# Deformable convolution: sampling weights handled four tiles and one tap at a time instead of two tiles and all taps at a time

### What is the reference?

```python
off = offset.reshape(B, K2, 2, Ho, Wo)          # K2 = 9 taps, from a first convolution
py = base_y[None] + off[:, :, 0]
px = base_x[None] + off[:, :, 1]
sampled = _bilinear_gather(x, py, px)           # [B, C, K2, 16, 16], zero outside
return jnp.einsum('bckhw,ock->bohw', sampled, w_flat)
...
x = x + _L0_conv_ref(_gn(x), L0_conv_w_off, L0_conv_b_off, L0_conv_w)
```

### What was edited?

One tap of four tiles per step.

Each of two passes (two images, that is four tiles) goes through the nine taps; a step is one tap with two halves of the image and two images. VectorE and GpSimd write one tap of four tiles (1,024 elements a partition) per instruction, where they wrote six taps (1,536) or three taps (768) of one tile. A step still turns eight blocks of 128 columns and copies 1,024 columns. A product of a step has 256 columns, so there are four a step where a full group had eight of 128 columns. There are 18 steps where there were 20 groups. The first products wait for the hats of four tiles, which ScalarE now makes back to back at the start, and the other two sets of hats in steps 1 and 2. TensorE waits for one tap, not for all taps of two tiles. The copy of the result, the turning back and the adding come once per pass, so two times in place of four, each over twice the columns; statistics stay by pair of tiles.

```diff
         xn_pad = part(0, B, 20, 20, room=room2)
         off_cm = part(2 * N, HW, room=room2)
         xn_cm = part(3 * N, N, room=room2)
-        samp_t = part(4 * N, 2, 4, 2, P, room=room2)
+        samp_t = part(4 * N, 2, 2, 2, HW, room=room2)
         hat = part(6 * N, T, K2, 2, 16, room=room2)
         conv_cm = sb("conv_cm", [P, 2, P])
         t3 = sb("t3", [P, T, C])
@@ -181,7 +181,7 @@
         out_cm = part(8 * N, N)
 
         block = ctx.enter_context(nc.Block())
-        GROUPS = 5
+        DVE_TAPS = 6
         HALF = T // 2
 
         def tiles(h):
@@ -192,18 +192,15 @@
 
         def columns(h):
             return slice(N // 2 * h, N // 2 * h + N // 2)
-
-        def group_blocks(g):
-            return range(4 * g, min(4 * g + 4, 2 * K2))
 
         def pair_tiles(c):
             first = 4 * (c // 2) + c % 2
             return slice(first, first + 3, 2)
 
-        def pair_columns(c):
-            first = c % 2 * 512 + c // 2 * P
-            return slice(first, first + P)
-
+        def samples(ip, k0, k1):
+
+            hy, hx = hat[:, 4 * ip:4 * ip + 4, k0:k1, 0], hat[:, 4 * ip:4 * ip + 4, k0:k1, 1]
+            return samp[:, :, k0], hy[:, :, 0].unsqueeze(3).to_broadcast([P, 4, 16, 16]), hx[:, :, 0].unsqueeze(2).to_broadcast([P, 4, 16, 16])
 
         def scan_view(t, v):
 
@@ -261,21 +258,21 @@
                                           gn_grp[:, 2 * b:2 * b + 1], gn_rstd[:, b:b + 1], ALU.subtract, ALU.mult)
             last.then_inc(sem("xn_cm"), 1)
 
-            for t in range(T):
-                pool.wait_ge(sem("hat_ready"), t // 2 + 1)
-                if t >= 4 and t % 2 == 0:
-                    pool.wait_ge(sem("samp_turned"), GROUPS * (t // 2 - 1))
-                hy = hat[:, t, 6:9, 0, :].unsqueeze(3).to_broadcast([P, 3, 16, 16])
-                hx = hat[:, t, 6:9, 1, :].unsqueeze(2).to_broadcast([P, 3, 16, 16])
-                pool.tensor_tensor(samp[:, t % 4, 6:9], hy, hx, ALU.mult).then_inc(sem("samp_pool"), 1)
+            for ip in range(2):
+                pool.wait_ge(sem("hat_ready"), 2 * ip + 2)
+                for k in range(DVE_TAPS, K2):
+                    if ip == 1:
+                        pool.wait_ge(sem("samp_turned"), k + 1)
+                    out_k, hy, hx = samples(ip, k, k + 1)
+                    pool.tensor_tensor(out_k, hy, hx, ALU.mult).then_inc(sem("samp_pool"), 1)
 
 
             pool.wait_ge(sem("loaded_g1"), 16)
             pool.tensor_tensor(l1_w[:], cst("l1_w_in")[:, 0:INNER].unsqueeze(1).to_broadcast([P, 6, INNER]),
                                cst("l1_w_taps").rearrange("p (k o) -> p k o", k=6), ALU.mult).then_inc(sem("l1_w"), 1)
             pool.memset(m_in[:], 0.0).then_inc(sem("cleared"), 1)
-            pool.wait_ge(sem("samp_dve"), T)
-            pool.wait_ge(sem("samp_pool"), T)
+            pool.wait_ge(sem("samp_dve"), 2 * DVE_TAPS)
+            pool.wait_ge(sem("samp_pool"), 2 * (K2 - DVE_TAPS))
             pool.wait_ge(sem("cleared"), 3)
             pool.wait_ge(sem("loaded_g1"), 16)
             for d in range(2):
@@ -441,20 +438,19 @@
                 act.activation(part, part, ACT.Relu, scale=-1.0, bias=1.0).then_inc(sem("hat_ready"), 1)
 
             for t in range(T):
-                if t in (0, 3):
-                    hats(t // 3)
+                if t == 0:
+                    hats(0)
+                    hats(1)
                 act.wait_ge(sem("y_psum"), t + 1)
                 act.activation(y_taps[:, t], (PC, PD, PB)[t % 3][:, 0:K2 * C], ACT.Copy).then_inc(sem("y_taps"), 1)
 
-            for n in range(PAIRS * GROUPS):
-                c, g = divmod(n, GROUPS)
-                if g == 1 and c < 2:
-                    hats(c + 2)
-                w = 256 * len(group_blocks(g))
+            for n in range(2 * K2):
+                if n in (1, 2):
+                    hats(n + 1)
                 act.wait_ge(sem("samp_turned"), n + 1)
                 if n >= 2:
                     act.wait_ge(sem("conv_group"), n - 1)
-                act.activation(samp_t[:, n % 2].rearrange("p u i l -> p (u i l)")[:, 0:w], (PB, PC)[n % 2][:, 0:w], ACT.Copy)\
+                act.activation(samp_t[:, n % 2].rearrange("p u i l -> p (u i l)"), (PB, PC)[n % 2][:, :], ACT.Copy)\
                    .then_inc(sem("samp_t"), 1)
 
             act.wait_ge(sem("stat_var"), 2)
@@ -746,21 +742,22 @@
 
             x_tm = cst("x_tm").rearrange("p (t c) -> p t c", t=T)
 
-            def products(c):
-                dve.wait_ge(sem("hat_ready"), c + 1)
-                if c >= 2:
-                    dve.wait_ge(sem("samp_turned"), GROUPS * (c - 1))
-                for t in (2 * c, 2 * c + 1):
-                    hy = hat[:, t, 0:6, 0, :].unsqueeze(3).to_broadcast([P, 6, 16, 16])
-                    hx = hat[:, t, 0:6, 1, :].unsqueeze(2).to_broadcast([P, 6, 16, 16])
-                    dve.tensor_tensor(samp[:, t % 4, 0:6], hy, hx, ALU.mult).then_inc(sem("samp_dve"), 1)
-
-            def evict(c):
-                dve.wait_ge(sem("conv_group"), GROUPS * (c + 1))
-                dve.tensor_copy(conv_cm[:, c % 2], PD[:, pair_columns(c)]).then_inc(sem("conv_cm"), 1)
+            def products(ip):
+                dve.wait_ge(sem("hat_ready"), 2 * ip + 2)
+                for k in range(DVE_TAPS):
+                    if ip == 1:
+                        dve.wait_ge(sem("samp_turned"), k + 1)
+                    out_k, hy, hx = samples(ip, k, k + 1)
+                    dve.tensor_tensor(out_k, hy, hx, ALU.mult).then_inc(sem("samp_dve"), 1)
+
+            def evict(ip):
+                dve.wait_ge(sem("conv_group"), K2 * (ip + 1))
+                if ip == 1:
+                    dve.wait_ge(sem("conv_turned"), 2)
+                dve.tensor_copy(conv_cm[:].rearrange("p h l -> p (h l)"), PD[:, ip * 512:ip * 512 + HW]).then_inc(sem("conv_cm"), 1)
 
             def residual(c):
-                dve.wait_ge(sem("conv_turned"), c + 1)
+                dve.wait_ge(sem("conv_turned"), c - c % 2 + 2)
                 dve.tensor_tensor(x1[:, pair_tiles(c)], PA[:, c * P:(c + 1) * P].rearrange("p (i c) -> p i c", i=2),
                                   x_tm[:, pair_tiles(c)], ALU.add).then_inc(sem("x1"), 1)
                 dve.wait_ge(sem("x1"), c + 1)
@@ -770,15 +767,12 @@
                 for t in range(T)[pair_tiles(c)]:
                     step(dve.bn_aggr(l1_mv[:, t], l1_stats[:, t]))
 
-            products(0)
-            products(1)
-            products(2)
-            evict(0)
-            residual(0)
-            products(3)
-            for c in range(1, PAIRS):
-                evict(c)
-                residual(c)
+            for ip in range(2):
+                products(ip)
+            for ip in range(2):
+                evict(ip)
+                residual(2 * ip)
+                residual(2 * ip + 1)
             settle()
 
             then(dve.tensor_tensor(l1_sq[:], l1_mv[:, :, 0], l1_mv[:, :, 0], ALU.mult))
@@ -1249,44 +1243,48 @@
                 taps(t)
 
             def turn(n):
-                c, g = divmod(n, GROUPS)
-                if g == 0:
-                    pe.wait_ge(sem("samp_dve"), 2 * c + 2)
-                    pe.wait_ge(sem("samp_pool"), 2 * c + 2)
+                ip, k = divmod(n, K2)
+                if k < DVE_TAPS:
+                    pe.wait_ge(sem("samp_dve"), DVE_TAPS * ip + k + 1)
+                else:
+                    pe.wait_ge(sem("samp_pool"), (K2 - DVE_TAPS) * ip + k - DVE_TAPS + 1)
                 if n < 2:
                     pe.wait_ge(sem("y_taps"), T - 2 + 2 * n)
                 if n >= 2:
                     pe.wait_ge(sem("samp_t"), n - 1)
-                dst = (PB, PC)[n % 2]
-                for j, u in enumerate(group_blocks(g)):
+                for u in range(2):
                     for i in range(2):
-                        src = samp[:, 2 * c % 4 + i, u // 2, u % 2 * 8:u % 2 * 8 + 8].rearrange("p y x -> p (y x)")
-                        last = pe.transpose(dst[:, (2 * j + i) * P:(2 * j + i + 1) * P], src, ident)
+                        for h in range(2):
+                            col = ((2 * u + i) * 2 + h) * P
+                            last = pe.transpose((PB, PC)[n % 2][:, col:col + P],
+                                                samp[:, 2 * h + i, k, 8 * u:8 * u + 8].rearrange("p y x -> p (y x)"), ident)
                 last.then_inc(sem("samp_turned"), 1)
 
             def convolve(n):
-                c, g = divmod(n, GROUPS)
+                ip, k = divmod(n, K2)
                 pe.wait_ge(sem("samp_t"), n + 1)
-                for j, u in enumerate(group_blocks(g)):
+                for u in range(2):
                     for i in range(2):
-                        image = 2 * (c // 2) + i
-                        last = pe.matmul(PD[C * i:C * i + C, pair_columns(c)],
-                                         y_taps[:, 2 * image + u % 2, u // 2 * C:(u // 2 + 1) * C], samp_t[:, n % 2, j, i],
```

(25 more changed lines are left out.)

### Where does the old version spend its time?

The page is one execution under the profiler, slowest core; times in us unless marked ns, Lnnn a source line. Parts: engine busy times, 40 slices in busy tenths (PEclk is TensorE's granted clock), DMA queues, the critical chain, the costliest instruction groups (busy, mean ns, idle before and its releaser), DMA issues.

```text
span 478.8 us, 5165 instructions
## 1 busy us (share of the span) xinstructions
PE 365.4 (76%) x1688; PEld 200.0 (42%) x1688; DVE 331.0 (69%) x695; ACT 185.2 (39%) x306; POOL 177.1 (37%) x126
## 2 busy tenths in 40 slices
PE   2889967976777768778669984866996884947994
PEld 1478854421232223223444431633653472535441
DVE  3686244689999999999554388573677798375275
ACT  3556432588556553655020003612561304620000
POOL 4567820038999965666450000300641000100000
PEclk9999985996999998999968996555698595556998
DMA  8600000000000000000000000000000000000001
GB/s 338 262 1 3 2 1 1 0 0 1 1 0 0 0 0 0 0 0 0 1 1 0 0 1 2 0 0 0 1 0 2 0 1 1 0 0 1 0 1 22
DMA packets 1462, 7.73 MB, mean 16 GB/s; under 512 B 288, under 2 KB 672, under 8 KB 928
## 3 DMA queue, kind: packets, MB, share of 16 engines
q1 hardware_dynamic: 1440, 7.45, 3.9%
HBM read 7.19 MB, written 0.26 MB: 16 GB/s over the span
## 4 chain that ended last, share of the span: by engine, by line
PE 28%; DVE 24%; issue 7%; ACT 4%; POOL 1%; DVEq 0%; POOLq 0%; PEldq 0%
PE psum_a L1538 3%; PE psum_b L1538 3%; DVE room L1158 2%; PE psum_a L1485 2%; PE psum_d L1570 2%; DVE ln_stats L841 2%; ACT room L657 2%; DVE psum_a L917 2%; DVE psum_d L917 2%; PE psum_d L1505 1%; DVE ln_aff L1035 1%; DVE room L1010 1%; PE psum_d L1554 1%; PE psum_c L1554 1%; DVE room L1007 1%
## 5 line engine op out<-in xcount | busy, mean ns | idle before, releaser
L335 POOL TENSOR_TENSOR room<-room 128x1024 f32<-128x1024 f32 x32 | 75.4, 2356 | 25.5 <-DVE room L925 24.1
L1437 PE MATMUL psum_b<-room,pack_g 128*128 128x512 f32 x128 | 62.5, 613 | 6.4 <-POOL room L335 3.7
L561 ACT ACTIVATE room<-psum_c 128x1024 f32<-128x1024 f32 x30 | 30.7, 1024 | 48.3 <-PE psum_c L1430 48.3
L925 DVE TENSOR_TENSOR_SCAN room<-room,psum_a 128x1024 f32<-128x1024 f32 x16 | 36.6, 2287 | 3.5 <-DVE psum_a L917 2.7
L925 DVE TENSOR_TENSOR_SCAN room<-room,psum_d 128x1024 f32<-128x1024 f32 x16 | 36.6, 2287 | 3.4 <-DVE psum_d L917 2.7
L553 ACT ACTIVATE room<-room,m_a 128x1020 f32<-128x1020 f32 x32 | 36.4, 1137 | 1.6 <-DVEq L911 1.6
L1437 PEld LDWEIGHTS psum_b<-room,pack_g 128*128 128x128 f32 x128 | 24.2, 195 | 30.3 <-issue 16.1
L1485 PE MATMUL psum_a<-pack_g,ln_out 128*64 128x128 f32 (+1 forms) x48 | 13.4, 415 | 27.9 <-DVE ln_out L861 27.9
L270 POOL TENSOR_TENSOR room<-room 128x768 f32<-128x768 f32 x8 | 21.5, 2713 | 12.3 <-ACT room L441 4.8
L409 ACT ACTIVATE ln_ve<-ln_mv,pack_gx 128x4 f32<-128x4 f32 x20 | 5.9, 297 | 48.9 <-DVE ln_mv L844 48.9
L396 POOL TENSOR_TENSOR room<-room,c_r 128x1024 f32<-128x1024 f32 x8 | 15.2, 1894 | 24.7 <-DVE c_r L1123 24.7
(11 more groups left out here) (347 smaller groups left out, 806.1 us busy)
## 6 DMA issues: line engine op xcount, KB each, us to landing
pack_gc<-in_gc SPq DMA_DIRECT2D x1, 1593.0 KB, 13.8
pack_gm<-in_gm SPq DMA_DIRECT2D x1, 1196.0 KB, 10.4
pack_gm<-in_gm SPq DMA_DIRECT2D x1, 1192.0 KB, 16.1
pack_g<-in_g SPq DMA_DIRECT2D x1, 1151.5 KB, 6.3
pack_g<-in_g SPq DMA_DIRECT2D x1, 1012.0 KB, 8.1
pack_gx<-in_gx SPq DMA_DIRECT2D x1, 640.5 KB, 3.5
out<-room SPq DMA_DIRECT2D x2, 128.0 KB, 2.4
pack_low<-in_low SPq DMA_DIRECT2D x1, 224.0 KB, 8.1
```

The source lines that it names most:

```text
L335: pool.tensor_tensor(m_hc[:, k % 2], m_h[:, k % 2], m_cs[k], ALU.mult).then_inc(sem("m_hc"), 1)
L561: act.activation(m_cs[k], PC[:, :], ACT.Copy).then_inc(sem("m_cs"), 1)
L925: dve.tensor_tensor_scan(m_h[:, slot, order], m_da[:, d, slot, order], (PA, PD)[slot][:, order], 0.0, ALU.mult, ALU.add).then_inc(sem("m_h ...
L1437: last = pe.matmul(PB[:, h * 512:(h + 1) * 512], ident, m_hc[:, slot, h * 512:(h + 1) * 512], start=first, stop=last_one, skip_group_check ...
```

### What were the times without the change?

| | |
|---|---|
| Time, median of three runs | 480.17 us |
| The profiled execution: its own time, its span | 480.64 us, 478.8 us |
| Busy share of the span: TensorE, its weight loads, VectorE, ScalarE, GpSimd | 76%, 42%, 69%, 39%, 37% |
| Stretch 25 to 35 us: busy TensorE, VectorE, ScalarE, GpSimd | 9.44, 7.64, 5.84, 5.98 us of 10.00 |
| Stretch 35 to 45 us: the same | 10.00, 5.89, 5.91, 6.56 us of 10.00 |
| Stretch 45 to 64.3 us: the same | 18.58, 6.93, 9.32, 16.35 us of 19.30 |
| Granted TensorE clock in these three stretches | 1.00 |

### What did the forecast say?

TensorE, nearly always busy, was taken to set the pace. A last product about 1.3 us earlier was nearly all cancelled by about 1.2 us more at the end, giving 479.8 us, range 477.0 to 482.2 us.

### Faster or slower?

The kernel now needs 0.87% more time.

The changed kernel takes 486.81 us (median of 20 runs, 483.01 to 488.38) where the kernel before takes 482.87 us in as many runs beside it: 1.0087 times the time before, 95% interval 1.0061 to 1.0113. It is slower by about 4 us. The ratio leaves out, as slow, the four runs of the kernel before that took over 488 us, and none of the changed kernel's; with all runs the medians give 1.0082. The profiled execution took 486.5 us with a span of 484.7 us, against 480.64 and 478.8 us.

What follows compares the result with a forecast made beforehand.

Steps and rivals of the forecast that it cites:

- the gain that was forecast: Whole kernel: last product about 1.3 us earlier, nearly all cancelled by about 1.2 us more at the stage's end.
- A step costs as much as before, because products of 256 columns stream twice as long.: Steady steps on TensorE: half the products, each twice the columns, so still about 2.04 us a step.
- The first turn comes 1 us earlier, and the last product 1.3 us earlier.: Stage start: waiting for one tap brings the first turn about 1 us forward; the last product ends about 1.3 us earlier.
- The maps come at TensorE's pace, 2.0 us each.: Tap maps: twelve instructions of 1,024 elements replace eight of 1,536, each about 2.0 us, just TensorE's pace.
- The second pair's addition behind the last copy costs 1.2 us.: Stage end: a second addition of 0.29 us, its statistics, longer copy and turning back add about 1.2 us.
- The rest of the kernel only shifts.: Everything after the stage: claimed only to move in time; no size given.

### Why was the prediction wrong: the clock at the end of the stage?

The prediction was 479.8 us, in a range of 477.0 to 482.2 us; the kernel took 486.81 us, 1.0087 (1.0061 to 1.0113) of the time before. The main cause is a wait of 1.23 us that the change makes ahead of the second layer's pooling: as it ends, TensorE's granted clock falls from 1.00 to 0.50 (2.4 to 1.2 GHz), and the work behind it runs at the lower level. With that wait filled by products that compute nothing new, the kernel took 483.04 us, 1.0020 (0.9993 to 1.0048).

Not all of the 7.0 us between forecast and measurement is the change's. The forecast started from 480.17 us, the median of three runs of the kernel before; twenty have a median of 482.87 us, which by itself lies outside the range. That is 2.7 us; the gain that was forecast and did not come is 0.4, and the change's loss the other 3.9.

- *A step costs as much as before, because products of 256 columns stream twice as long.* Right: eight instructions of 256 columns take 1.08 us where sixteen of 128 took 1.09, and a step takes 2.04 us. Half the weight loads are worth nothing here.
- *The first turn comes 1 us earlier, and the last product 1.3 us earlier.* Wrong in size. The first turn came 0.1 us later, apart from the 0.57 us that lay ahead of the stage, and the last copy 0.28 us earlier. The second hats, ahead of ScalarE's copies of the tap products, leave TensorE idle for 2.14 us, and its clock is at 0.50 from 21.4 to 24.8 us, so the tap products are slow just where the start hangs on them. But the hats are not all of it: with them back in their old place the first turn came at 24.53 us, TensorE then waited for maps, and the last product ended no earlier.
- *The maps come at TensorE's pace, 2.0 us each.* Not so even: VectorE's twelve took 1.58 us on average, but the first four, beside GpSimd's, 9.84/4 = 2.46 us each. In the changed kernel TensorE waits for none of them; with the hats back in their old place it waited about 0.75 us for each of three at the start.
- *The second pair's addition behind the last copy costs 1.2 us.* Right as far as it went: from the start of the last copy to that of the last addition it took 1.83 us, where it took 0.71.
- *"The rest of the kernel only shifts."* This is the step that failed. The sum took every instruction behind the addition at its old duration. But the second addition leaves TensorE without work from 64.51 to 65.73 us, and the clock falls at the end of that wait, at 65.8 us, where in the kernel before it fell at 68.1 us. Pooling and mean take 1.92 and 1.02 us for 1.12 and 0.61, so 1.15 us are lost up to the totals. The clock also comes back later, at 89.7 us for 85.2, so that the next layer's inputs start another 0.69 us late. Behind them the profiled execution loses 2.65 us more, where nothing was changed. One such place, timeline of TensorE, the kernel before and then the changed one:

```profile
235.53 3.79 PE L1472 MATMUL psum_a<-pack_g,room 128*128 128x64 f32 x32 [1.66 <-DVE room L941]
```

```profile
238.66 6.02 PE L1470 MATMUL psum_a<-pack_g,room 128*128 128x64 f32 x32 [1.66 <-DVE room L935]
```

The same 32 products after the same wait of 1.66 us take 6.02 us for 3.79. This loss need not be the change's. In the kernel before, with no edit but the pooling by pairs, the same place took 5.60 us in its profiled execution:

```profile
235.94 5.60 PE L1473 MATMUL psum_a<-pack_g,room 128*128 128x64 f32 x32 [1.66 <-DVE room L941]
```

There the whole stretch behind the next layer's inputs took 394.9 us, where the profiles of the kernel before and of the changed one have 392.7 and 395.3.

Two runs tie the loss to the idle engine. With the pooling of earlier pairs moved into the wait the changed kernel took 482.37 us, 0.9995 (0.9960 to 1.0030) of the time before; with the pooling left in place and idle products put into the wait it took 483.04 us. In both, the mean ran at full clock and the path from the end of the last copy to the totals took 3.45 us, for 4.63 in the changed kernel and 2.49 before. So the second pair itself costs 0.96 us there and the clock 1.18. The times agree with a loss by the clock and not by the work: at a mean granted clock of 0.811 five runs of the changed kernel took 484.46 to 486.50 us, and six of the kernel before, beside the experiments, 486.81 to 487.14. The changed kernel has more runs at low clocks: all 20 lie from 0.802 to 0.818, where 25 of the 58 runs of the kernel before stand at 0.827 or 0.828. The pooling by pairs put into the kernel before gave 0.9985 (0.9949 to 1.0020), no difference that shows.

The Trainium skill, "TensorE: Matmul & The Clock Gate", section "What's actually happening", says that the throttled clock is the default and that activity releases it. The traces agree: in the changed kernel the granted clock was 1.00 from 30 to 62 us, with TensorE busy for 31.83 of 32.00 us, and 0.50 from 66 to 84 us, behind the gap, with 11.30 of 18.00 us.

What stays open is how large the tail's share is alone. The kernel before with only its last two pairs finished together took 1.0027 (0.9995 to 1.0059) of its time, which holds no loss as well as half a per cent, but not the 0.87% of the whole change; in its profile the clock fell over 1 us after the wait and not with its end. The local losses to the clock, 1.15 and 0.69 us, are under half of the 4 us. How much of the later losses follows from the earlier fall, and how much from the execution, was not tried.

### What carries over to other kernels?

When a batch grows, look at what its last piece leaves for the engines that wait behind it. A tail that is longer by 1 us on VectorE can be a gap of TensorE, and a gap of TensorE may cost its length and then half the clock of what follows; price the products behind a new gap at both levels of the clock. Other work that is ready, such as the pooling of earlier pairs, belongs into the gap. And fewer, longer products gained nothing here, where the weight loads already hid behind the streaming (1.08 us for 1.09). Last, take the base of a forecast from many runs: here the median of three was 2.7 us below that of twenty.

### What did the runs show of the hardware that was not expected?

The clock fell at the end of a wait of only 1.23 us in the changed kernel, with the second hats early or late, while in the kernel before with the tail of the change the same 1.23 us passed at 1.00 and the clock fell over 1 us after their end. Nor is the start the same each time: a wait of 1.50 us ahead of the first turn passed at 1.00 in the kernel before, and in that other profile, with the same code up to there, the clock fell to 0.50 in it. It depends on the execution, then, as well as on the wait. The same page of the Trainium skill, "TensorE: Matmul & The Clock Gate", section "What's actually happening", says that the point at which the clock is released is run-variable. The traces agree, and for the fall too: the two executions just told fell at different places. The times vary with the clock: the unchanged kernel took 480.0 to 488.8 us in 20 runs, and in the runs beside the experiments executions of 479.91 and 483.13 us had mean granted clocks of 0.827 and 0.818. A change of 1 us at a gap of TensorE can thus be worth several, and one profile doesn't tell how many.
